# Half of a value projection moved beside attention, in a transformer layer on eight cores

**Trace summary.** The page is one execution under the profiler, slowest core; times in us unless marked ns, Lnnn a source line. Parts: engine busy times, 40 slices in busy tenths (PEclk is TensorE's granted clock), DMA queues, the critical chain, the costliest instruction groups (busy, mean ns, idle before and its releaser), DMA issues.

```text
span 699.5 us, 15199 instructions; the slowest of 8 cores (687.9 to 699.5 us)
## 1 busy us (share of the span) xinstructions
PE 622.4 (89%) x4906; PEld 294.3 (42%) x4992; DVE 342.9 (49%) x659; ACT 428.5 (61%) x554; POOL 138.5 (20%) x223
## 2 busy tenths in 40 slices
PE   0589998798999989899998969979769999999997
PEld 0245443344444444444444433434324444444443
DVE  3224414335555554546455433653798654634506
ACT  3628845587878979677897962354108755734260
POOL 7000004203121110312112041000700150611500
PEclk9989999899999999999999978999978999999999
DMA  9985106614140140402210169000790030110202
GB/s 186 250 138 166 46 16 83 108 31 55 30 55 25 30 56 25 57 27 39 42 32 26 30 100 276 2 1 1 139 162 1 1 121 0 80 42 1 120 1 120
DMA packets 44618, 47.68 MB, mean 68 GB/s; under 512 B 24448, under 2 KB 34688, under 8 KB 44544
## 3 DMA queue, kind: packets, MB, share of 16 engines
q0 software_dynamic: 23552, 14.68, 16.2%
q1 hardware_dynamic: 18336, 30.43, 13.5%
q10 hardware_dynamic: 2656, 1.61, 0.8%
HBM read 44.61 MB, written 8.39 MB: 76 GB/s over the span
## 4 chain that ended last, share of the span: by engine, by line
PE 73%; DMA 8%; DVE 8%; issue 4%; SPq 2%; ACT 2%; POOL 1%; DVEq 0%; ACTq 0%; POOLq 0%
PE psP L274 13%; PE psO L334 10%; PE psS L325 10%; PE psS L307 7%; PE psP L291 6%; PE psS L452 6%; PE psS L436 5%; DMA swp<-qraw 5%; PE psS L444 4%; PE psO L444 4%; DMA wvsb<-wv 4%; SPq L909 2%; ACT er L546 2%; PE psO L452 2%; PE psO L436 2%
## 5 line engine op out<-in xcount | busy, mean ns | idle before, releaser
L546 ACT ACTIVATE er<-psS 128x1024 bf16<-128x1024 f32 (+1 forms) x320 | 273.6, 896 | 106.2 <-PE psS L325 92.3
L871 POOL TENSOR_SCALAR_AFFINE_SELECT em<-er 128x256 bf16<-128x256 bf16 x128 | 53.9, 427 | 379.0 <-ACT er L546 377.7
L325 PE MATMUL psS<-qt,kt 64*128 64x512 bf16 (+3 forms) x640 | 116.3, 360 | 10.1 <-ACT er L546 9.9
L334 PE MATMUL psO<-vsb,er 128*128 128x65 bf16 x1920 | 108.2, 195 | 6.4 <-DVE aoi L690 5.6
L334 PEld LDWEIGHTS psO<-vsb,er 128*128 128x128 bf16 x1920 | 78.3, 98 | 52.7 <-issue 50.6
L274 PE MATMUL psP<-h1t,wk 128*128 128x512 bf16 x234 | 69.5, 390 | 7.4 <-DVE ao L698 6.2
L274 PE MATMUL psP<-h1t,wq 128*128 128x512 bf16 x228 | 67.4, 381 | 6.4 <-DVE ao L698 3.3
L325 PEld LDWEIGHTS psS<-qt,kt 64*128 64x128 bf16 x640 | 31.3, 93 | 91.5 <-issue 82.6
L307 PE MATMUL psS<-wvsb,h1t 128*128 128x512 bf16 x248 | 61.8, 401 | 7.1 <-DMA wvsb<-wv 4.8
L897 POOL TENSOR_TENSOR ax<-ax,vtmp 128x512 f32<-128x512 f32 x24 | 40.0, 1696 | 109.3 <-DVE vtmp L833 109.3
L633 DVE CAST qraw<-psP 128x512 bf16<-128x512 f32 x59 | 40.5, 688 | 41.6 <-PE psP L274 37.1
(11 more groups left out here) (89 smaller groups left out, 760.3 us busy)
## 6 DMA issues: line engine op xcount, KB each, us to landing
ax<-x SPq DMA_DIRECT2D x16, 512.0 KB, 9.6
out<-ax SPq DMA_DIRECT2D x16, 512.0 KB, 2.6
swp<-qraw SPq DMA_DIRECT2D x236, 32.0 KB, 1.9
xri<-x SPq DMA_DIRECT2D x10, 512.0 KB, 5.1
wvsb<-wv POOLq DMA_DIRECT2D x16, 128.0 KB, 13.0
wk<-wk POOLq DMA_DIRECT2D x8, 256.0 KB, 5.4
wq<-wq POOLq DMA_DIRECT2D x8, 256.0 KB, 6.1
wosb<-wo POOLq DMA_DIRECT2D x8, 256.0 KB, 6.8
```

The costliest lines, as they stand in the source:

```text
L325: ins = t.matmul(psS[n % 2][:, 512 * h:512 * h + 512 - r0], kt[p % 2][64 * h:64 * h + 64, 128 * J:128 * J + 128], qt[p % 2][64 * h:64 * h ...
L334: return t.matmul(psO[:, 512 * h + 65 * b:512 * h + 65 * b + 65], weights, vsb[:, 1040 * J + 130 * p + 64 * h:1040 * J + 130 * p + 64 * h ...
L546: a.activation(er[n % 4][:, :].rearrange("p (a b) -> p a b", a=2)[:, :, 0:w], psS[n % 2][:, :].rearrange("p (a b) -> p a b", a=2)[:, :, 0: ...
L871: g.affine_select(em[k][:, :].rearrange("p (a b) -> p a b", a=2), er[n % 4][:, :].rearrange("p (a b) -> p a b", a=2)[:, :, 0:128], [[0, 2] ...
```

**Starting point.**

- time, median of 3 runs: 702.06 us (701.38 to 703.15)
- the profiled execution's own time: 701.32 us
- its span, on the slowest of 8 cores (687.9 to 699.5): 699.5 us
- TensorE (PE) busy: 622.4 us (89%)
- ScalarE (ACT) busy: 428.5 us (61%)
- VectorE (DVE) busy: 342.9 us (49%)
- GpSimd (POOL) busy: 138.5 us (20%)
- first and last exp of attention start at: 107.7 and 492.6 us

**Task.**

```python
h = layernorm(x)
q, k, v = heads(h @ Wq), heads(h @ Wk), heads(h @ Wv)
q, k = apply_rope(q), apply_rope(k)
sim = where(causal, q @ k.T * 64 ** -0.5, -inf)
x = x + merge(softmax(sim) @ v) @ Wo + bo
h = layernorm(x)
h_prev = concatenate([zeros(1, C), h[:-1]])
xr = mu_r * h + (1 - mu_r) * h_prev
xk = mu_k * h + (1 - mu_k) * h_prev
x = x + sigmoid(xr @ W_r) * (square(relu(xk @ W_k)) @ W_v)
```

**Change tried.** Only the first half of the heads' values (half 0) is projected in the first stage, with six of the eight groups of queries and keys of pair 0; ScalarE and VectorE evacuate the values in turn, and VectorE rotates the first groups between the statistics of the x tiles. The second half of the values and its weights come later: its 16 groups are fillers of pairs 0 to 3. Groups 6 and 7 of each pair are fillers of that pair itself. Fillers are dealt out by single matmuls. The diagonal of a unit takes three steps for four: blocks 1 and 3 share one. The loads of `wosb` move from pair 0 to pair 4, those of `wrsb` from the first two units of the last pair to its third. In the last pair the output projection is spread evenly over the steps, statistics, second normalisations and the receptance mixes of the first chunk move into it, and five of the bias additions go from VectorE to GpSimd.

```diff
-STEPS = [(p, ic, k) for p, ic in UNITS for k in range(4 * ic + 4)]
+STEPS = [(p, ic, k) for p, ic in UNITS for k in range(4 * ic + 3)]
+DIAGONAL = [(0,), (1, 3), (2,)]
...
+    own = [("qk", _p, 6), ("qk", _p, 7)]
+    ahead = [("qk", _p + 1, g) for g in range(6)]
+    if _p < 4:
+        late = [("v", 4 * _p + i, 1) for i in range(4)]
+        FILLERS.append(own + late[:1] + ahead[:2] + late[1:2] + ahead[2:4] + late[2:3] + ahead[4:] + late[3:])
+        MATMULS.append([4, 2, 2] + [4, 2, 2, 2, 2, 2, 2] + [4, 2, 2, 2, 3, 3, 2, 3, 3, 3, 3]
+                       + [4, 2, 2, 2, 2, 3, 3, 2, 3, 3, 3, 3, 3, 3, 4])
...
+    elif _p < NP - 1:
+        FILLERS.append(own + ahead)
...
+    else:
+        FILLERS.append(own + [("wo", i // 2, i % 2) for i in range(24)])
...
+TR_AT.update({tt: (tt + 1,) for tt in range(1, TT - 1)})
+GROUPS_AT = {4 * (g // 2) + 3 + g % 2: g for g in range(6)}
...
                 norm_stats(j, x_tile(j), s_mv)
...
+                if j >= 5 and j % 2 == 1:
+                    value_evacuate(j - 4)
...
+                if j - 4 in GROUPS_AT:
+                    project_evacuate(0, GROUPS_AT[j - 4])
+                if j - 6 in GROUPS_AT:
+                    rotate(0, GROUPS_AT[j - 6])
...
+            load_values(0)
             load_pair(0)
             g.memset(bass.AP(vsb, 64, [[16640, 128], [130, 128], [1, 1]]), 1.0).then_inc(s_ones, 1)
+            g.wait_ge(s_h1, 11)
+            load_values(1)
             load_pair(1)
...
-                    if p == 0 and ic in (1, 2):
+                    if p == 4 and ic >= 1 and 3 * (ic - 1) + k < CC:
                         if ic == 1 and k == 0:
...
-                        load(wo, wo_t, 4 * (ic - 1) + k, s_wo)
...
+                        load(wo, wo_t, 3 * (ic - 1) + k, s_wo)
...
+                if ic == 2 and p == NP - 1:
+                    g.wait_ge(s_pmm, SLOT["qk", p, 7] + 1)
+                    for cb in range(CC):
+                        load(wr, wrt_t, cb, s_wr)
+            for a in range(10, 15):
+                bias(a)
...
+            BIAS_AT = {19: 7, 23: 8, 26: 9}
+            STATS_AT = {8: 0, 10: 1, 12: 2, 14: 3, 18: 4, 20: 5, 24: 6, 25: 7}
+            MIX_AT = {30: (0, 1), 31: (2,), 32: (3, 4), 33: (5,), 34: (6,), 35: (7,)}
...
             v.wait_ge(s_pv, NS)
-            v.wait_ge(s_pev, SLOT[("t2", 3, 0)] + 1)
-            v.wait_ge(s_self, count[0])
-            ready = difference(0, 0)
-            ready = receptance_mix(0, range(0, 4), ready)
-            residual(0)
-            residual(1)
-            receptance_mix(0, range(4, 8), ready)
-            for m in range(2, 8):
-                residual(m)
-            for a in range(4, 8):
-                tile_stats(a)
-            for cb in range(CC):
-                mix(0, cb, mukb, xk, s_xk)
-                if cb == 1:
-                    row_shift(4, 4, s_rs2, 2, s_nb2)
+            for i in range(CC):
+                mix(0, i, mukb, xk, s_xk)
+                residual(i)
```

More of the change, by code:

```diff
@@ L21 @@
 UNITS = [(p, ic) for p in range(NP) for ic in range(TCH)]
-STEPS = [(p, ic, k) for p, ic in UNITS for k in range(4 * ic + 4)]
+STEPS = [(p, ic, k) for p, ic in UNITS for k in range(4 * ic + 3)]
+SP = 36
 NS = len(STEPS)
[L24 to L74, removed]
+U_FIRST = [SP * p + sum(4 * i + 3 for i in range(ic)) for p, ic in UNITS]
+U_LAST = [U_FIRST[u] + 4 * ic + 2 for u, (p, ic) in enumerate(UNITS)]
+DIAGONAL = [(0,), (1, 3), (2,)]
+MASKED = [1, 3, 4]
+def blocks(ic, k):
+    if k < 3:
+        return [(4 * ic + d, 384 if d == 3 else 0, 128 * d) for d in DIAGONAL[k]]
+    return [(k - 3, 0, 0)]
@@ new lines, in width @@
+def width(k):
+    return 256 if k == 2 else 512
+TR_AT = {0: (0, 1)}
+TR_AT.update({tt: (tt + 1,) for tt in range(1, TT - 1)})
+GROUPS_AT = {4 * (g // 2) + 3 + g % 2: g for g in range(6)}
+FILLERS, MATMULS, AFTER = [], [], []
+for _p in range(NP):
+    own = [("qk", _p, 6), ("qk", _p, 7)]
[5 more added lines that the diff above has]
+                       + [4, 2, 2, 2, 2, 3, 3, 2, 3, 3, 3, 3, 3, 3, 4])
+        AFTER.append({0: [("ao", 4 * _p - 1, 0)], 1: [("ao", 4 * _p, 0)], 3: [("ao", 4 * _p + 1, 0)],
+                      7: [("ao", 4 * _p + 2, 0)]})
+    elif _p < NP - 1:
+        FILLERS.append(own + ahead)
+        MATMULS.append([4, 2, 2] + [3, 1, 1, 1, 1, 1, 0] + [4, 1, 1, 2, 0, 2, 2, 2, 2, 2, 2]
+                       + [4, 1, 1, 2, 2, 2, 0, 2, 2, 2, 2, 2, 2, 2, 2])
+        AFTER.append({0: [("ao", 4 * _p - 1, 0)], 1: [("ao", 4 * _p, 0)], 2: [("ao", 4 * _p + 1, 0)],
+                      5: [("ao", 4 * _p + 2, 0)]})
+    else:
+        FILLERS.append(own + [("wo", i // 2, i % 2) for i in range(24)])
+        MATMULS.append([4, 2, 2] + [4, 2, 2, 8, 8, 8, 8] + [8, 8, 8, 8, 7, 7, 6, 6, 6, 7, 6]
+                       + [6, 6, 7, 6, 5, 5, 6, 5, 5, 6, 5, 5, 6, 5, 5])
+        AFTER.append({0: [("ao", 27, 0)], 1: [("ao", 28, 0)], 7: [("ao", 29, 0)], 15: [("t2", 0, 0)],
+                      16: [("ao", 30, 0)], 17: [("t2", 1, 0)], 19: [("t2", 2, 0)], 20: [("t2", 3, 0)]})
+    assert sum(MATMULS[_p]) == 8 * len(FILLERS[_p]) and len(MATMULS[_p]) == SP
@@ new lines, with pieces, finished @@
+del AFTER[0][0]
+def pieces(p, s):
+    lo = sum(MATMULS[p][:s])
+    hi = lo + MATMULS[p][s]
+    return [(i, max(lo, 8 * i) - 8 * i, min(hi, 8 * i + 8) - 8 * i) for i in range(lo // 8, (hi + 7) // 8)]
+def finished(p, s):
+    done = []
+    for i, _, m1 in pieces(p, s):
+        if m1 == 8:
+            done += [FILLERS[p][i]] + AFTER[p].get(i, [])
+    return done
+SLOTS = [("qk", 0, g) for g in range(6)]
+ROTATE_AT = {}
+for _n in range(NS):
+    for _user in finished(_n // SP, _n % SP):
+        SLOTS.append(_user)
+        if _user[0] == "qk":
+            ROTATE_AT[_n + 4] = _user[1:]
@@ L155, in _build_nc @@
     ax = ([sb(f"ax{i}", [128, 1024], F32, AXA + 4096 * i) for i in range(6)]
[L156 to L161, removed]
+          + [sb("ax6", [128, 1024], F32, QK + 20480)]
+          + [sb(f"ax{7 + i}", [128, 1024], F32, H1T + 4096 * i) for i in range(4)]
+          + [sb(f"ax{11 + i}", [128, 1024], F32, ROPE + 4096 * i) for i in range(4)]
+          + [sb("ax15", [128, 1024], F32, QK + 12288)])
+    q0raw = qraw + [sb(f"q0raw{g}", [128, 512], BF16, AO + 16384 + 2048 * g) for g in range(3, 6)]
+    q0swp = swp + [sb(f"q0swp{g}", [128, 512], BF16, AO + 17408 + 2048 * g) for g in range(3, 6)]
     xring = [sb(f"xri{i}", [128, 1024], F32, AO + 4096 * i) for i in range(4)]
@@ L178, in _build_nc, with raw_rows, swapped_rows @@
     dmix = sb("dmix", [128, 4096], BF16, WO)
[L180 to L184, removed]
+    def raw_rows(e):
+        return q0raw[e] if e < 6 else qraw[e % 3]
+    def swapped_rows(e):
+        return q0swp[e] if e < 6 else swp[e % 3]
     def x_tile(j):
-        return ax[j] if j < 6 else xring[(j - 6) % 4]
+        return ax[j] if j < 7 else xring[(j - 7) % 4]
     psS = [nc.alloc_psum_tensor(f"psS{k}", [128, 1024], F32) for k in range(2)]
@@ L219, in _build_nc @@
         s_id, s_rot, s_mu, s_bo = sem("s_id"), sem("s_rot"), sem("s_mu"), sem("s_bo")
-        s_x0 = [sem(f"s_x0{i}") for i in range(6)]
+        s_x0 = [sem(f"s_x0{i}") for i in range(7)]
         s_xl = [sem(f"s_xl{i}") for i in range(4)]
@@ L224, in _build_nc @@
         s_swp = [sem(f"s_swp{k}") for k in range(3)]
-        s_swp0 = [sem(f"s_swp0{g}") for g in range(8)]
+        s_swp0 = [sem(f"s_swp0{g}") for g in range(6)]
         s_ax = [sem(f"s_ax{i}") for i in range(TT)]
@@ L278, in project, with value_project @@
                     ins.then_inc(s_pmm, 1)
+            def value_project(bank, tt, half, cb0, cb1):
+                for cb in range(cb0, cb1):
+                    ins = t.matmul(bank, h1t[:, 2048 * cb + 128 * tt:2048 * cb + 128 * tt + 128],
+                                   wv[:, 1024 * cb + 512 * half:1024 * cb + 512 * half + 512],
+                                   start=(cb == 0), stop=(cb == CC - 1))
+                return ins
             def unit_transpose(u):
@@ L297, in pe @@
             t.wait_ge(s_id, 16)
-            for i, (tt, half) in enumerate(VSEQ):
-                for j in TR_AT.get(i, ()):
+            for tt in range(TT):
+                for j in TR_AT.get(tt, ()):
                     first_transpose(j)
                 t.wait_ge(s_tev, tt + 1)
[L302 to L305, removed]
-                for cb in range(CC):
[L307 to L312, removed]
+                if tt == 0:
+                    t.wait_ge(s_wv[0], 8 * 16)
+                if tt >= 4:
+                    t.wait_ge((s_vev, s_vd)[tt % 2], tt // 2 - 1)
+                value_project(ring4(tt), tt, 0, 0, CC).then_inc(s_vmm, 1)
+                if tt in GROUPS_AT:
+                    project(0, GROUPS_AT[tt], 0, CC)
             def scores(n):
                 p, ic, k = STEPS[n]
-                r0 = rel(k)
-                J = key_block(ic, k)
                 if k == 0:
@@ L320, in scores, with values @@
                 if n < 2:
```

(183 more changed lines are left out.)

168 lines of the change are left out of this document (54 added, 114 removed).

**Outcome.** New time over old: 0.9644, so faster.

The changed kernel takes 678.21 us (median of 4 runs, 672.79 to 679.6) against 702.06 us of the kernel before (median of 3 runs); the ratio over all these runs is 0.9644 with a 95% interval of 0.9577 to 0.9712.

A forecast was written before the change was run, and what follows sets the result against it. TensorE was taken to bound the kernel, busy in 622.4 of 699.5 us. Of 37 us in gaps and lost clock some 34 return, 3 more may come and 5 be lost: 702 - 32 = 670 us, between 654 and 690.

The forecast's parts named there:

- What moves costs the same there, so only idle time can be won.: Work moved from first stage into attention: same cost there; only TensorE's idle time and time at lower clock can be won.
- Loading half of the weights later leaves the traffic to x, so the 4.8 us should go.: First stage: TensorE's 4.8 us wait for the value weights should vanish once half of them load later.
- strongest way to the other side: Late swaps hold up the next x tile; three in the first stage, one in pair 4: about 710 us; slower: 0.09.
- From 400 to 425 us it is idle for 7.6 us at 0.73, with the loads of the receptance weights under way.: TensorE gap of 7.6 us, plus 4.7 us lost clock; the receptance weight loads move behind the last swap.
- At the joint: TensorE idle 4.0 and 5.5 us, lost clock 1.0 and 1.4 us, partly for h2m; mixes now run beside the last pair.
- New swap waits in the first stage and pair 4 may cost 5 us.: A cost of 5 us, set against the gains, for new swap waits in the first stage and pair 4.
- Three short diagonal steps for four and single-matmul fillers may give 3 us more.: A possible further 3 us from three short diagonal steps instead of four and from fillers of single matmuls.

**Why the prediction was right in direction and 8 us too good.**

The prediction summed 702 - 32 = 670 us; the kernel takes 678.2 us, a gain of 24 us. The direction held, and so did most of the mechanisms. What was mis-sized is the price of the moved values and of the output weights in their new place, together put at 5 us; and some of what came out as summed did so by luck.

**The main cause.** The gain is made at the end of attention. By stages (mean of 8 cores) the last pair of heads lost 9.0 us and all behind the last exp 11.9 us, together 20.9 of 22.2 us. The first stage lost 23.3 us and pair 0 2.3 us, but pairs 1 to 6 took 24.4 us more, so that nearly nothing is left of it. TensorE's idle time fell from 11.6 to 6.3 us in the last pair and from 15.4 to 5.2 us behind the last exp. Three parts make this up:

- The receptance weights, loaded behind the last row swap (one of the small transfers that rotate queries and keys) instead of across it: the kernel before with this alone lost 5.0 us in the last pair (85.6 to 80.6 us).
- The joint, the stretch between attention and the feed-forward part: with mixes, statistics and second normalisations put back behind attention the stretch behind the last exp grew by 11.4 us, and TensorE waited 6.3 us at one place for a normalised tile. The same work beside the last pair costs 4.9 us there, so the joint is worth some 6 us net (5.3 us by the measured times).
- What is left of the last pair, some 9 us (9.0 + 4.9 - 5.0). No run isolates it. Between the kernel with the receptance weights alone moved and the changed kernel with the joint put back, TensorE's idle time in this pair falls from 7.6 to 3.2 us and its granted clock rises from 0.93 to 1.00. A gap at 460 us of the kernel before is a part of it: a second normalisation waited 4.3 us for VectorE and held up an exp, and TensorE waited 3.9 us for that. The change does the statistics and normalisations in other steps, spreads the output projection and gives four bias additions (tiles 10 to 13; the section on the change says five) to GpSimd; which of them closed the gap stays open.

**"What moves costs the same there, so only idle time can be won."** Right, and yet the half of the values that the change is named after is a loss. With all values in the first stage again and the rest as changed, the kernel took 671.0 and 671.3 us, 7 us less than 678.2 us. TensorE is busy 25.9 us less in the first stage through the move and 26.1 us more in pairs 0 to 3, where it fills 4.8 us of idle time. But the first stage, with less work for TensorE, is idle for 6.8 us more (30.1 against 23.3), most of it in the gap told next: with the loads of the moved half's weights released later it was idle for 24.8 us. So the move takes 19.2 us off the first stage and puts 21.3 us on pairs 0 to 3: 2.1 of the 7 us. Another 3.6 us fall in pair 4 (49.5 against 45.9 us). Of these 2.0 us are a wait for VectorE to copy the last of the moved groups out of its bank; the other 1.6 us stay open, and so do 1.1 us in pairs 5 and 6.

**"Loading half of the weights later leaves the traffic to x, so the 4.8 us should go."** The wait for the weights went, but the later loads meet the row swaps, which VectorE now takes between the statistics of the x tiles: it stood 9.6 us at one swap, and TensorE 8.6 us behind it. This is the chain that the prediction gave as its strongest way to the other side. It happened once in the first stage, at the size foretold, not three times, and also in pair 4 (8.4 us at one swap). Releasing the loads later (at the last x tile, not the eleventh) brought the first exp 6.2 us forward and lengthened pair 0 by 4.9 us. Releasing them earlier (at the fifth) moved the gap to 40 to 60 us, where VectorE waited for a table of the rotation instead (5.4 us). Either gave 676.7 to 676.9 us, which these runs can't tell from 678.2 us: the loads cost about the same in all three places.

**"From 400 to 425 us it is idle for 7.6 us at 0.73, with the loads of the receptance weights under way."** The mechanism was right, but the sum counted 7.6 + 4.7 = 12.3 us here, and moving these loads alone gave 5.0 us in that stage. That the last pair with the joint put back is 13.9 us shorter than before (85.6 to 71.7 us), close to 12.3, is luck: the rest comes from what the sum didn't contain, such as the gap at 460 us. At the joint it counted 4.0 + 5.5 + 1.0 + 1.4 = 11.9 us, just what the stretch behind the last exp lost, but put at nothing the 4.9 us that the same work costs beside the last pair.

**"New swap waits in the first stage and pair 4 may cost 5 us."** Mis-sized. Pair 4 alone grew by 7.2 us (42.3 to 49.5), with the output weights now loaded there; without the moved values it grew by 3.6 us, while pair 0, which these weights had left, took 6.2 us less (47.6 to 41.4). So the move of these loads won little, and in the changed kernel nothing that the stages show. No run moves them alone. Three portions were still bursts: one load to a unit took 4.2 us off pair 4 and put 2.2 us on pairs 5 and 6.

**"Three short diagonal steps for four and single-matmul fillers may give 3 us more."** Hardly: without the moved values, pairs 1 to 3 took 123.3 us against 124.0 us before.

The predicted 670 us is thus close to what the change gives without the moved half (671 us), partly by luck. What was missed is that the move itself opens gaps in the stage that it relieves and in those behind it.

**What to carry to other kernels.**

Before moving work from one stage into another, look for idle time of the bound engine in the stage that receives it, and for what else sets the length of the stage that gives it up: here the one got 21.3 us longer for 19.2 us saved in the other. Where an engine that works in program order waits for small transfers all through a loop, a bulk load cost that loop in each place tried here: look for a place where no such transfer is due (behind the last swap it saved 5.0 us) before merely moving it elsewhere or cutting it into smaller portions. And read the result by stages: moves that gain and moves that lose show in the total as one number.

**What the runs showed of the hardware.**

A 32 KB transfer within the core, a part of a row swap, that otherwise lands after 1.8 us (median in pair 5) took 2.8 us in the median and up to 8.0 us in pair 4, where loads of 256 KB were issued from GpSimd's queue, up to three to a unit; with one load to a unit it took at most 4.8 us. The swaps are issued from SyncE's queue, so it is not their place behind these loads in one queue that delays them. The Trainium skill, "DMA: Bandwidth & Descriptors", section "Queues, rings and completion order", says that each DMA engine takes turns between its queues packet by packet, and that a transfer's semaphore write lands only after every earlier write of that engine, across queues. Either could lie behind the 8.0 us; no run here separates them.

TensorE's granted clock fell in and behind the holes of the changed kernel: it was 0.73 at 60 to 70 us, where TensorE was busy for 2.15 of 10 us; 0.67 at 295 to 300 us, where it was busy for 0.78 of 5 us; 0.64 in the next 5 us, where it was busy again; and 1.00 in the 5 us from 305 us. In the kernel with the output weights loaded one portion to a unit the longest wait of TensorE in pairs 4 and 5 (core 1) is 2.2 us, and the clock over them is 0.98:

```profile
265.00:361.00 96.00, 87.34 (x944) 39.70 (x944) 43.96 (x93) 73.22 (x79) 21.18 (x44) 0.98 0.36 57
```
